# Norm chains on GpSimd without the offset where VectorE applies alone, and the first key products and the last D-times-x addition placed ahead of the second chunk

## What was changed

Where VectorE alone normalises, GpSimd's chain is the sum with eps and the power, and the count goes up by two after the power. Where ScalarE takes part, the offset is still made; the count then goes up by one after the power, which is what VectorE's two tiles wait for, and by one more after the offset. In the last round of sublayer 6 VectorE's normalising of chunk 1 moves behind the last add_d, and TensorE's first key products move ahead of the last gated batch's transposes and those of chunk 1.

```diff
+        def rstd_at(layer, c):
+            return 2 * (NC * layer + c)
+        def by_scalar_engine(layer, c):
+            return layer in BURST and not (layer == 5 and c >= 2)
...
             def normaliser(stats, scale, offset, c, eps):
                 t = slice(CT * c, CT * (c + 1))
+                link(g.tensor_scalar(scale[:, t], stats[:, t, 1], eps, None, ALU.add))
                 g.tensor_scalar(offset[:, t], stats[:, t, 0], -1.0, None, ALU.mult)
-                link(g.tensor_scalar(scale[:, t], stats[:, t, 1], eps, None, ALU.add))
                 link(g.tensor_tensor(scale[:, t], scale[:, t], mhalf[:, t], ALU.pow))
                 return g.tensor_tensor(offset[:, t], offset[:, t], scale[:, t], ALU.mult)
...
-                normaliser(mv, rstd, nmr, c, 1e-5).then_inc(s_rstd, 1)
+                t = slice(CT * c, CT * (c + 1))
+                both = by_scalar_engine(layer, c)
+                link(g.tensor_scalar(rstd[:, t], mv[:, t, 1], 1e-5, None, ALU.add))
+                if both:
+                    g.tensor_scalar(nmr[:, t], mv[:, t, 0], -1.0, None, ALU.mult)
+                power = g.tensor_tensor(rstd[:, t], rstd[:, t], mhalf[:, t], ALU.pow)
+                if both:
+                    power.then_inc(s_rstd, 1)
+                    pool.wait_ge(s_rstd, rstd_at(layer, c) + 1)
+                    g.tensor_tensor(nmr[:, t], nmr[:, t], rstd[:, t], ALU.mult).then_inc(s_rstd, 1)
+                else:
+                    power.then_inc(s_rstd, 2)
...
             def ln_apply(layer, c):            # ScalarE
-                act.wait_ge(s_rstd, NC * layer + c + 1)
+                act.wait_ge(s_rstd, rstd_at(layer, c) + 2)
...
             def ln_apply(layer, c):            # VectorE
-                dve.wait_ge(s_rstd, NC * layer + c + 1)
+                dve.wait_ge(s_rstd, rstd_at(layer, c) + 1)
...
-                    dve.wait_ge(s_rstd, NC * layer + NC)
+                    dve.wait_ge(s_rstd, rstd_at(layer, NC - 1) + 1)
                     normalise(x_tok, mv, rstd, (NT - 2, NT - 1)).then_inc(s_xtok, 1)
...
                         scores_out(b + 1)
-                    if b == 7:
-                        ln_apply(6, 1)
...
             add_d(BATCH - 1)
+            ln_apply(6, 1)
             ln_stats(6, 2)
...
             x_transpose(7, 0)
-            y_transpose(BATCH - 1)
-            x_transpose(7, 1)
             pe.wait_ge(s_pad, 1)
             pe.wait_ge(s_wmix, 2)
             key(0)
+            y_transpose(BATCH - 1)
+            x_transpose(7, 1)
             out3(3)
```

More of the change, by code:

```diff
@@ L1358, in _ @@
             ln_stats(4, 3, 2 * NC + 4)
-            dve.wait_ge(s_rstd, NC * 4 + NC)
+            dve.wait_ge(s_rstd, rstd_at(4, NC - 1) + 1)
             normalise(x_tok, mv, rstd, (NT - 2, NT - 1)).then_inc(s_xtok, 1)
@@ L1522, in _ @@
             ln_stats(7, 3)
-            dve.wait_ge(s_rstd, NC * 7 + NC)
+            dve.wait_ge(s_rstd, rstd_at(7, NC - 1) + 1)
             normalise(x_tok, mv, rstd, (NT - 2, NT - 1)).then_inc(s_xtok, 1)
```

## The computation

```
x = layernorm(x + sublayer_k(x)),  k = 0..7
layernorm(x) = (x - mean) / sqrt(var + 1e-5)

sublayer 6 (state space):  y = y_diag + y_off + D * x;  y = y * silu(z)
                           y = y * rsqrt(mean(y*y) + eps) * norm_w;  out = y @ W_out.T
sublayer 7 (channel mix):  k = xk @ W_k;  r = sigmoid(xr @ W_r)
                           out = r * (square(relu(k)) @ W_v)
                           xk, xr mix x with x of the token before
```

## Where the time went without the edit

| what | value |
|---|---|
| median of 3 runs | 517.33 us (516.2 to 518.87) |
| profiled execution, its own time | 516.98 us |
| span of the profiled execution | 515.2 us |
| TensorE (PE) matmul busy | 458.3 us, 89% of the span |
| VectorE (DVE) busy | 314.0 us, 61% |
| ScalarE (ACT) busy | 216.8 us, 42% |
| GpSimd (POOL) busy | 209.3 us, 41% |
| share of the chain that ended last | PE 59%, DVE 15%, POOL 9%, issue 6%, ACT 6% |

### Its profile

The page is one execution under the profiler, slowest core; times in us unless marked ns, Lnnn a source line. Parts: engine busy times, 40 slices in busy tenths (PEclk is TensorE's granted clock), DMA queues, the critical chain, the costliest instruction groups (busy, mean ns, idle before and its releaser), DMA issues.

```text
span 515.2 us, 7412 instructions
## 1 busy us (share of the span) xinstructions
PE 458.3 (89%) x2543; PEld 325.1 (63%) x2543; DVE 314.0 (61%) x866; ACT 216.8 (42%) x433; POOL 209.3 (41%) x272
## 2 busy tenths in 40 slices
PE   3878899899989899999999999987679989999793
PEld 2547578667765676666666689566255646667572
DVE  1687727199565793333333215787587789977585
ACT  1224633684351256333333231106515772463435
POOL 3596598000051696000000012697322315875624
PEclk9999999999999999999999999998589999999998
DMA  5930000400000000222222000000000000000002
GB/s 132 268 80 1 1 1 1 118 2 2 1 0 0 1 1 1 60 60 59 59 60 59 2 1 0 1 2 1 0 0 2 0 1 0 2 0 2 1 1 83
DMA packets 24813, 13.71 MB, mean 27 GB/s; under 512 B 7100, under 2 KB 24392, under 8 KB 24776
## 3 DMA queue, kind: packets, MB, share of 16 engines
q1 hardware_dynamic: 24776, 13.24, 9.5%
HBM read 12.18 MB, written 1.05 MB: 26 GB/s over the span
## 4 chain that ended last, share of the span: by engine, by line
PE 59%; DVE 15%; POOL 9%; issue 6%; ACT 6%; DMA 2%; SPq 1%; POOLq 0%; DVEq 0%; ACTq 0%
PE ps L1858 6%; PE ps L1828 5%; PE ps L1862 4%; PE ps L1887 4%; PE ps L1706 3%; DVE arena_b L1396 3%; PE ps L1667 3%; PE ps L1660 3%; PE ps L1724 3%; PE ps L1714 3%; PE ps L1805 2%; PE ps L1554 2%; POOL rstd L573 2%; PE ps L1746 2%; ACT x_tok L750 2%
## 5 line engine op out<-in xcount | busy, mean ns | idle before, releaser
L571 POOL TENSOR_SCALAR nmr<-mv 128x4 f32<-128x4 f32 x32 | 7.8, 243 | 204.8 <-DVE mv L1122 203.5
L1298 DVE TENSOR_TENSOR arena_a<-ps,arena_b 128x320 f32<-128x320 f32 (+1 forms) x64 | 31.4, 491 | 64.3 <-PE ps L1862 53.3
L894 ACT ACTIVATE arena_b<-ps 128x320 f32<-128x320 f32 (+1 forms) x64 | 27.9, 436 | 58.8 <-PE ps L1858 58.7
L1858 PE MATMUL ps<-arena_b,arena_a 128*128 128x320 f32 x128 | 46.1, 443 | 2.0 <-DVE arena_a L1298 1.0
L1117 DVE TENSOR_TENSOR x_tok<-ps,x_tok 128x512 f32<-128x512 f32 x20 | 13.6, 680 | 43.2 <-PE ps L1887 20.0
L1127 DVE TENSOR_SCALAR x_tok<-x_tok,mv,rstd 128x128 f32<-128x128 f32 x78 | 25.3, 386 | 18.7 <-POOL nmr L574 17.8
L573 POOL TENSOR_TENSOR rstd<-rstd,mhalf 128x4 f32<-128x4 f32 x32 | 34.6, 1080 | 2.7
L637 POOL TENSOR_TENSOR arena_a<-arena_a 128x640 f32<-128x640 f32 x16 | 27.4, 1747 | 17.1 <-DVE arena_a L1271 12.5
L1862 PE MATMUL ps<-arena_b,arena_a 128*128 128x320 f32 x96 | 33.7, 432 | 0.0
L1858 PEld LDWEIGHTS ps<-arena_b,arena_a 128*128 128x128 f32 x128 | 22.8, 189 | 16.5 <-issue 7.0
L1222 DVE SCALAR_TENSOR_TENSOR arena_a<-arena_a 128x128 f32<-128x128 f32 x126 | 33.3, 351 | 0.0
(11 more groups left out here) (292 smaller groups left out, 1086.9 us busy)
## 6 DMA issues: line engine op xcount, KB each, us to landing
arena_a<-in_L_ffn_w SPq DMA_DIRECT2D x16, 192.0 KB, 2.8
arena_a<-in_L_ffn_w SPq DMA_DIRECT2D x8, 224.0 KB, 2.4
x_tok<-in_L_attn_x SPq DMA_DIRECT2D x4, 256.0 KB, 7.7
arena_a<-in_L_ffn_w SPq DMA_DIRECT2D x32, 32.0 KB, 2.5
out<-x_tok SPq DMA_DIRECT2D x4, 256.0 KB, 2.3
arena_a<-in_L_ffn_w SPq DMA_DIRECT2D x2, 256.0 KB, 6.7
arena_a<-in_L_attn_W_q SPq DMA_DIRECT2D x1, 512.0 KB, 5.3
arena_a<-in_L_attn_W_k SPq DMA_DIRECT2D x1, 512.0 KB, 7.3
```

The costliest lines, as they stand in the source:

```text
L894: a.activation(esil[dst, n % 2, :], ps[src, 4 + n % 2, 0:HALF_SLOTS], ACT.Silu).then_inc(s_sil, 1)
L1298: v.tensor_tensor(eh[r, e % 2, j, HALF_SLOTS * hb:HALF_SLOTS * (hb + 1)], ps[r, (6 if full else 4) + m % 2, 0:HALF_SLOTS], esil[r, m % 2, ...
L1858: te.matmul(ps[:, 4 + n % 2, 0:HALF_SLOTS], ew13[e % 2][:, at:at + P], rhs, start=True, stop=True).then_inc(s_eh1, 1)
```

## Measured

New time over old: 0.9916, so faster.

| what | before | after |
|---|---|---|
| median, first comparison (6 runs each) | 516.91 us | 512.86 us (512.42 to 513.8) |
| ratio of the two, 95% interval | | 0.9916 (0.9891 to 0.9941) |
| before, 35 later runs beside the experiments | 516.62 us (514.17 to 520.71) | |
| profiled execution, its own time, span | 516.98, 515.2 us | 513.43, 511.7 us |
| GpSimd busy, instructions | 209.3 us, 272 | 199.4 us, 236 |

The kernel is faster by 4.05 us. The forecast was a gain of 3.15 us. Its ratio, 514.2 / 517.33 = 0.9939, lies inside the measured interval, but the forecast's range, 512.9 to 516.3 us, misses the median by 0.04 us.

What follows compares the result with a forecast made beforehand. TensorE bounds the whole span, but at the passage from sublayer 6 to 7 the waits run through GpSimd and VectorE. Sum: 1.1 + 0.25 + 1.8 = 3.15 us, giving 514.2 us; range 512.9 to 516.3, 8 in 10.

Steps and rivals of the forecast that it cites:

- the reordering: Passage from sublayer 6 to 7: key products fill TensorE's idle time, chunk 3's output projection starts near 486.15, gaining 1.8 us.
- the chains that ScalarE takes part in: GpSimd's norm chains where the offset is still made: they keep their length, so no gain from shortening.
- only two chains for VectorE alone lie on the path: One in sublayer 0 near 47 us, and chunk 0 of sublayer 6; about 0.55 us a chain, 1.1 us.
- Layer 4's two tiles on VectorE: Layer 4, where ScalarE takes part: VectorE's two tiles start some 0.25 us earlier.
- The rival: At the reordered passage VectorE and GpSimd delay each other, ScalarE's copy is late; ends near 518 us; 0.34 within, 0.04 slower.
- the end gains nothing: End of the kernel: ScalarE's offset is still last, so the gain there is nothing.

Runs made afterwards that it cites:

- the order alone: Kernel before with only the two moves at the passage from sublayer 6 to 7, GpSimd's chains as before: 515.21 us, ratio 0.9969.
- the chains alone: The changed kernel's GpSimd chains and counts, with the old order of VectorE and TensorE at the passage, against the kernel before: 514.74 us, ratio 0.9953.

## Looking back

### Why the prediction missed its range, though its path was right

The main cause of the gain is the one forecast, in two parts. GpSimd's norm chains became shorter where other engines wait for them: counted behind the input loads, 1.55 us by the output projection of chunk 2 in sublayer 6 against the trace of before, and 1.12 against the trace with the order alone changed, the other one with the old chains. And TensorE's idle time at the passage from there to the output projection of chunk 3 was filled: 7.51 us became 6.25, so 1.26 us. In the profiled pair the two parts make 2.74 us by the end of the last normalisation, where the prediction had 3.15.

Each part gains alone. With the chains alone the kernel took 514.74 us, with the order alone 515.21, so 1.88 and 1.41 us under before in the same batch (516.62), each with an interval of about 1.3 us to either side. The whole change, timed in the earlier comparison, took 512.86 us beside 516.91. The times are too coarse to show that the parts add up, and in the passage they do not: the chains alone take 0.63 us off it, the order alone 1.26, both together 1.26.

- **The step that failed is the base that the gain was taken from, with the range laid round it.** The prediction took its 3.15 us from one median of three runs, 517.33, and gave nothing to how far such a median can lie from the next. The six runs beside the changed kernel had 516.91. Over 35 later runs the kernel before had a median of 516.62 and lay anywhere from 514.17 to 520.71. In the profiles of the six kernels the second vector addition behind the input loads, which no edit touches, started between 14.70 and 16.74 us. Of the 3.54 us by which the changed kernel's trace ended its last normalisation earlier, 0.80 are from that start and not from the change. The forecast gain taken from 516.62 gives 513.5, and the same range moved with it would have held the measured 512.86. How much of the 4.05 us between the two medians is such a start is not shown, since only one run of each kernel was profiled.
- **Two sizes in the sum were wrong as well, in opposite directions:** the reordering was put too high and the chains that ScalarE takes part in were put at nothing (both below). That the forecast's ratio lies inside the measured interval owes something to this: with the reordering at its measured size alone, the sum would have been 2.6 us.
- **The reordering, TensorE's key products ahead of the last transposes and VectorE's last addition ahead of its normalising, was to bring 1.8 us and brought 1.26.** The passage went from 7.51 to 6.25 us. The forecast put the projection of chunk 3 before at 487.95, as the chain of waits has it, and not at the 487.79 of the timeline: 0.16. The rest are steps it made too short: from the transposes of chunk 0 to the first key product 1.38 us (479.72 to 481.10) instead of 1.26, the key products themselves 1.79 us instead of 1.72, and 1.29 us from the gated batch's transposes (482.89) to the projection (484.18) instead of 1.10, of which TensorE waits 0.25 for ScalarE's copy.
- **What the two moves do was taken together, and they are rivals for the same gap.** With TensorE's key products moved and VectorE's addition left where it was, the passage was 6.24 us, as with both. With the addition moved and the key products left, it was 5.44, and the trace kept the advantage to its end (30.14 us from the start of the passage, against 31.05 with both). The move of the addition removes the wait but for 0.20 us; the move of the key products covers it, and then holds the gated batch back behind 1.79 us of key products.
- **That only two chains for VectorE alone lie on the path, for 1.1 us, was right in kind.** Layer 0 gave 0.50 us. In layer 6 VectorE normalised chunk 0 0.66 us earlier against the start of the loop, of which 0.28 was gone at the projection of chunk 2. The chain of chunk 1 is on the path too, but only in the old order: with the chains alone the passage was 6.88 us and not 7.51.
- **That a chain for ScalarE keeps its length was wrong.** Before, two chains of layer 2 follow each other on GpSimd in 2.01 us (power at 146.26 and 148.27), after in 1.91:

```profile
146.26 1.04 POOL L573 TENSOR_TENSOR rstd<-rstd,mhalf 128x4 f32<-128x4 f32 x1
147.37 0.20 POOL L574 TENSOR_TENSOR nmr<-nmr,rstd 128x4 f32<-128x4 f32 x1
147.66 0.23 POOL L571 TENSOR_SCALAR nmr<-mv 128x4 f32<-128x4 f32 x1
147.96 0.23 POOL L572 TENSOR_SCALAR rstd<-mv 128x4 f32<-128x4 f32 x1
148.27 1.04 POOL L573 TENSOR_TENSOR rstd<-rstd,mhalf 128x4 f32<-128x4 f32 x1
```

The same place after the change, from its timeline:

```profile
144.85 1.04 POOL L593 TENSOR_TENSOR rstd<-rstd,mhalf 128x4 f32<-128x4 f32 x1
145.96 0.20 POOL L597 TENSOR_TENSOR nmr<-nmr,rstd 128x4 f32<-128x4 f32 x1
146.25 0.23 POOL L590 TENSOR_SCALAR rstd<-mv 128x4 f32<-128x4 f32 x1
146.57 0.23 POOL L592 TENSOR_SCALAR nmr<-mv 128x4 f32<-128x4 f32 x1
146.76 1.04 POOL L593 TENSOR_TENSOR rstd<-rstd,mhalf 128x4 f32<-128x4 f32 x1
```

The sum with eps now stands first, ahead of the negated mean. From the first of these operations to the power it is 0.51 us (146.25 to 146.76), where it was 0.61 before (147.66 to 148.27). That is 0.1 us a chain: two chains on the path in layer 2, three in layer 4, one in layer 5. The order of the two is not the whole cause: the norm chains inside sublayer 4 had it changed alike and took 0.51 us in both traces (354.12 to 354.63 before, 352.39 to 352.90 after). What else plays in stays open. Where the offset is gone, the power starts 0.37 us after the sum (477.60 to 477.97), so the negated mean ahead of it costs 0.14 though the power does not use it.

- **Layer 4's two tiles on VectorE were right in size:** they start 1.07 us after the last power instead of 1.35, 0.28 us less against 0.25 forecast. With the chains' tenths the layer brought 0.58 us (0.82 to 1.40). Sublayer 5 gave back 0.33 of it. TensorE took up work there at 365.24 instead of 367.45, and the granted clock shows the lower level (1.2 GHz) still in force:

```profile
368.00:370.00 2.00, 2.00 (x5) 1.04 (x4) 1.86 (x8) 1.20 (x3) 0.00 (x0) 0.50 0.00 0
370.00:372.00 2.00, 2.00 (x6) 0.82 (x5) 0.49 (x1) 0.00 (x0) 0.00 (x0) 0.58 0.00 0
```

These are before's (stretch, length, busy us of TensorE, its weight loads, VectorE, ScalarE and GpSimd, granted clock, DMA); after:

```profile
368.00:370.00 2.00, 2.00 (x6) 0.86 (x5) 0.26 (x1) 0.00 (x0) 0.00 (x0) 0.50 0.00 0
370.00:372.00 2.00, 2.00 (x7) 1.08 (x7) 0.67 (x1) 0.78 (x1) 0.00 (x0) 0.95 0.00 0
```

TensorE had been idle for 4.93 us ahead of that work before, and for 5.75 after. The work began 2.2 us earlier, but by the means of these rows full rate returned near 371.7 before and near 370.2 after, only 1.5 us earlier; the second set of four transposes took 0.71 us in the chain of waits instead of 0.44. This 0.33 holds for this pair only. With the order alone, whose chains are as before, the work began at 365.97 and full rate was back near 369.7 by the same working (0.57 between 368 and 370), so where it returns differs between traces with the same chains.

- **The rival, VectorE and GpSimd holding each other up, happened and cost nothing.** VectorE's normalising of chunk 1 took 2.06 us instead of 1.12 beside GpSimd's gating of 1.27 us. By source line, one of its four tiles took it all:

```profile
L1146 DVE TENSOR_SCALAR x_tok<-x_tok,mv,rstd x4: 332/334/1287, 479.0 to 480.8; 128x128 f32<-128x128 f32 x4
```

One tile took about as long as the gating, the others a quarter of that. The Trainium skill, "SBUF — State Buffer", section "Who interferes with whom", says that VectorE's tensor_scalar can run in a mode that also uses the ports it shares with GpSimd, and that whichever of the two engines issues first then holds that pair for its whole instruction while the other is blocked. The trace agrees: 1.287 us for one tile against 0.33. The normalising was done by 481.1, and TensorE wanted the chunk at 483.33. Without the move of the key products TensorE wanted it sooner and waited 0.20 us for it.

- **That the end gains nothing, because ScalarE's offset is still last there, was right:** from the first receptance product to the last normalisation's end it was 22.95 us before and 22.92 after.

Not shown: whether the whole change without the move of the key products is faster in the median of its runs. Its passage is 0.81 us shorter and its trace kept that to the end, but its time, 513.46 us, was not taken in one batch with that of the whole change (512.86).

### What to carry to other kernels

When two moves aim at the same idle time, work out each alone: one may remove the wait and the other merely cover it, and together they can be worth less than the better one. Size a chain of tiny operations by its dependences, since an operation ahead of the long one costs its issue even when nothing waits for it (0.14 us here). And compare traces from a point behind the input loads, take the base from many runs, and set a range by how far the runs of one kernel lie apart.

### What the runs showed of the hardware

Where VectorE and GpSimd start two operations with SBUF inputs within 0.05 us of each other, which one goes first differed between traces of the same lines. In five traces VectorE's 128x512 multiplication took 0.66 us and GpSimd's 128x1024 one 2.46 to 2.48; in one VectorE's took 2.41 and GpSimd's 1.91. The loser waited for the winner: 1.75 us for VectorE, about 0.55 for GpSimd. That one pair put its trace, the one with the chains alone, 1.0 us behind at VectorE's next normalisation. Such a race can spread the runs of a kernel by a part of what this change gained; that it does so in the runs without a profile is not shown.
